# A two-layer graph attention kernel: query and key transfers joined, division by the row sums moved to O^T, one GpSimd norm a step earlier

## The chip, the core and the metric

The kernel runs on one core of one Trainium2 chip. A core has five engines that each work through their own instruction list in order and meet only at semaphores: TensorE (PE, matrix products and transposes), VectorE (DVE), ScalarE (ACT), GpSimd (POOL) and SyncE (SP, which issues the DMA transfers here). The metric is the time of one execution on the device in microseconds (us).

## What is computed

The reference takes `x` (16 batches of 512 rows of 256 numbers) and a 0/1 adjacency matrix `adj` (512 x 512) that all batches share. Layer 1 is graph attention with 8 heads of 32 columns, a residual and a layer norm; layer 2 is a one-head graph attention on its output, with a residual and a norm again:

```
q, k, v = split_heads(h @ W.T + b)                     # 8 heads of 32 columns
scores  = where(adj == 0, -inf, q @ k^T * 32**-0.5)     # 512 x 512 per head
out     = softmax(scores) @ v                          # heads joined, then @ Wo.T + bo
x       = layernorm(x + out)
h       = x @ W                                        # 128 columns
e       = leaky_relu(h @ a0 + (h @ a1)^T, 0.2) - 1e9 * (1 - adj)
x       = layernorm(x + concat(softmax(e) @ h, h))
```

The softmax of layer 1 divides each row of exponentials by its sum. The rows are queries, so the division may be made before the product with V or after it.

## The kernel before

All data of a batch stays in SBUF; HBM sees one load of `x_in` and one store of `z` per batch. The work of one batch of layer 1 is cut into U = 16 steps. Step u handles one head (u mod 8) for one half of the queries (256 rows, as two tiles s = 0, 1 of 128). Layer 2 of the batch before, the projections of the next batch, and the last norms of the batch before that are spread over the same 16 steps by four small tables (`pe_step`, `act_step`, `dve_step`, `pool_step`), which say at which step each engine emits what. The order on each engine is thus written out by hand. Batches 0, 1, 15 and the tail after batch 15 are unrolled; batches 2 to 14 are a loop.

One step u of layer 1 goes like this:

- PE, `scores` (L347): the 128 x 512 scores of step u+4 (SCORE_LEAD), two tiles. One product gives full precision: `q_stack` and `k_stack` hold, on 96 partitions, three blocks of 32 rows (high and low parts of q and k).
- DVE, `mask` (L733): adds the mask and takes the row minimum, for step u+3 (LEAD), tile 0 and then tile 1; the sign of q is turned, so the minimum is the maximum.
- ACT, `exponential` (L589): exp of step u+2 (EXP_LEAD), with the row sums into `den`.
- DVE, `reciprocal` (L739): 1/den of step u+1 (NORM_LEAD), between the two masks.
- POOL, `normalize` (L941): multiplies the 128 x 512 probabilities of step u+1 by it, two tiles.
- PE, `probs_transposed` (L354): eight 128 x 128 transposes of the probabilities of step u into PSUM (`pt_bank`); ACT (`pt_first`, L595) and DVE (`pt_second`, L744) copy one tile each into `pt`. The next step's transposes wait for these copies.

Every four steps `pv_quad` (L369) multiplies the transposed probabilities of four heads with V into `o_bank`, which holds O^T (128 rows of head columns, 256 queries). One step later ACT copies it rounded into `ot_hi` (L613) and DVE the rest into `ot_lo` (L750). The quads of steps 0 to 3, 4 to 7, 8 to 11 fall into PE's steps 4, 8 and 12, the last into step 0 of the next batch, so its `ot_hi` and `ot_lo` are made in step 1, and `out_projection` (L320 to L322, tile half 1) runs in step 2, the DVE residual in step 3, the first norm's second half (POOL) after it, and the transposes of `x1` (L387) in steps 3 and 4.

The stacks: once the four tiles of q and k of the next batch are split into high and low parts (`qk_low` at DVE's steps 8 to 10), SP copies them from SBUF to SBUF into `q_stack` and `k_stack`, six DMAs of 128 KB for each of four groups g of heads (g and g+4), 24 per batch (L250). The scores of the next batch's heads 0 to 3 are PE's steps 12 to 15 and wait for group 0 to 3. In batch 0 eight of the 24 DMAs are issued by POOL.

In the texts below T0 is the start of the first of a batch's 24 stack transfers on SP, and R is the start of the scores of step 15, which need the last of them.

Of the kernel before, what the change touches and what calls it, by code (L numbers as in the profile page):

```python
# [25 lines left out]
P = 128  # L26
# [7 lines left out]
def gat_kernel(nc, x, adj, Wq, bq, Wk, bk, Wv, bv, Wo, bo, W1, a1, out):  # L34
# [16 lines left out]
    NORM_LEAD = 1  # L51
# [5 lines left out]
    with ExitStack() as ctx:  # L57
# [29 lines left out]
        q_hi = sb("q_hi", [P, C, N], F32R)  # L87
        q_lo = sb("q_lo", [P, C, N], F32R)
        k_hi = sb("k_hi", [P, C, N], F32R)
        k_lo = sb("k_lo", [P, C, N], F32R)  # L90
        q_stack = sb("q_stack", [3 * DH, H, N], F32R)
        k_stack = sb("k_stack", [3 * DH, H, N], F32R)
# [4 lines left out]
        den = sb("den", [P, RING, 2])  # L97
        rden = sb("rden", [P, RING, 2])
        pt = sb("pt", [P, PT_RING, T, HALF])
        ot_hi = sb("ot_hi", [P, C, N], F32R)  # L100
# [67 lines left out]
        pool_stacked = [sem(f"pool_stacked{g}") for g in range(G)]  # L168
# [7 lines left out]
        normed = sem("normed")  # L176
# [3 lines left out]
        pv_done = sem("pv_done")  # L180
        ot_hi_done = sem("ot_hi_done")
# [54 lines left out]
        Q_ROWS = (q_stack, (q_hi, q_hi, q_lo))  # L236
        K_ROWS = (k_stack, (k_hi, k_lo, k_hi))

        def wait_stacks(eng, g, batches_stacked):

            wait(eng, stacked[g], (6 * batches_stacked - 2) * 16)
            if isinstance(batches_stacked, int) and batches_stacked == 1:
                eng.wait_ge(pool_stacked[g], 2 * 16)

        def stack_rows(eng, g, stack, parts, rows, done):

            for r in rows:
                part = parts[r]
# [8 lines left out]
        def _(sp):  # L257
# [18 lines left out]
            def stack(a, g):  # L276
# [4 lines left out]
                stack_rows(sp, g, *Q_ROWS, (0, 1, 2), stacked)  # L281
                stack_rows(sp, g, *K_ROWS, (0, 1, 2), stacked)

# [3 lines left out]
            for g in range(G):  # L287
                stack_rows(sp, g, *Q_ROWS, (0, 1, 2), stacked)
                stack_rows(sp, g, *K_ROWS, (2,), stacked)

# [20 lines left out]
        def _(pe):  # L311
# [28 lines left out]
            def scores(g, u, batch, s):  # L340
# [6 lines left out]
                nc.tensor.matmul(s_bank[:, s, :], q_stack[:, head, q_tile], k_stack[:, head, :],  # L347
                                 start=True, stop=True).then_inc(scores_done, 1)

            def probs_transposed(g, u, s):  # L350
                wait(pe, normed, 2 * g + s + 1)
# [220 lines left out]
        def _(act):  # L572
# [34 lines left out]
            def ot_high(b, quad_of_batch):  # L607
# [3 lines left out]
                if quad == 0:  # L611
                    wait(act, wo_done, 2 * (b - 1) + half + 1)
# [460 lines left out]
```

## Time and profile before

| | us |
|---|---|
| median of 3 runs | 1012.01 |
| lowest, highest | 1008.99, 1012.15 |
| the profiled execution | 1009.82 |
| its span, first to last instruction | 1008.0 |

| engine | busy us | share |
|---|---|---|
| PE | 886.1 | 88% |
| DVE | 782.6 | 78% |
| ACT | 752.5 | 75% |
| POOL | 681.0 | 68% |

The profile page gives busy time per engine, the span in 40 slices, the chain of work that ended last followed back from the end, and the costliest groups of instructions. The trace behind it answers more closely: every instruction in order of time with what it waited for, the chain piece by piece, and busy times in stretches. From batch 3 to batch 14 each batch takes 58.6 to 58.9 us from R to R, so one batch, the one from R at 438.84 us to R at 497.48 us, stands for fourteen (batches 1 to 14); its share of the time is what counts. A busy PE is not a PE at its peak, since matrix products are pipelined and their ends modelled.

### The profile page before, as it was taken

Reading aid. Unit: us, or ns where it says so; the run is one execution under the profiler, and the core shown is the slowest. Engines: PE = TensorE matmul, PEld = TensorE weight load, DVE = VectorE, ACT = ScalarE, POOL = GpSimd, SP = SyncE. Lnnn points to the kernel's source line nnn. Section 1 sums busy time; section 2 is a strip of 40 time slices with the busy share of each in tenths; the row PEclk is TensorE's granted clock in tenths of the full one; section 3 lists DMA queues with packets and bytes.
Section 4 is the critical chain, followed back from the end, with each engine's and each line's share of the span. In section 5 each row is a group of like instructions: output and inputs, shape, how many; then the busy total and the mean of one; then the engine's idle time right before and its main releaser. Section 6 shows DMA issues by size and latency. Waiting matters only on the chain.

```text
span 1008.0 us, 25692 instructions
## 1 busy us (share of the span) xinstructions
PE 886.1 (88%) x7184; PEld 712.3 (71%) x7184; DVE 782.6 (78%) x2264; ACT 752.5 (75%) x1829; POOL 681.0 (68%) x1022
## 2 busy tenths in 40 slices
PE   5798979899898998989999898989989898998863
PEld 4475867777777776777777677777777677777653
DVE  4677777978878887887888788787978878797733
ACT  2666967869688796968779696877969687795923
POOL 2536658677676867767686776768677676867834
PEclk9798999999999999999999999999999999999877
DMA  6323141403315140331514033151503315150000
GB/s 182 89 56 72 33 116 44 111 15 85 81 42 125 42 112 13 88 79 42 125 42 114 12 90 76 42 125 42 118 10 92 72 42 125 42 120 6 22 21 21
DMA packets 50256, 70.14 MB, mean 70 GB/s; under 512 B 7345, under 2 KB 25393, under 8 KB 50225
## 3 DMA queue, kind: packets, MB, share of 16 engines
q1 hardware_dynamic: 49840, 68.71, 27.1%
q0 software_dynamic: 384, 1.05, 0.5%
q8 instruction: 15, 0.25, 0.1%
q14 instruction: 17, 0.13, 0.0%
HBM read 11.01 MB, written 8.39 MB: 19 GB/s over the span
## 4 chain that ended last, share of the span: by engine, by line
PE 36%; SPq 22%; issue 13%; POOL 11%; ACT 7%; DVE 5%; DMA 5%; POOLq 1%; DVEq 0%; ACTq 0%
SPq L250 22%; PE o_bank L369 9%; PE pt_bank L354 8%; PE s_bank L347 5%; POOL probs L941 4%; DMA k_stack<-k_hi 4%; PE m L399 3%; ACT probs L589 3%; PE m L482 3%; POOL rstd L951 2%; PE m L320 2%; PE m L322 2%; PE m L321 2%; DVE xt_lo L713 1%; DVE k_lo L718 1%
## 5 line engine op out<-in xcount | busy, mean ns | idle before, releaser
L941 POOL TENSOR_SCALAR probs<-probs,rden 128x512 f32<-128x512 f32 x512 | 373.6, 742 | 218.8 <-DVE rden L739 214.6
L733 DVE CUSTOM_DVE_ANT_0 probs<-s_bank,mask 128x512 f32<-128x512 f32 x512 | 348.8, 682 | 88.0 <-PE s_bank L347 79.3
L589 ACT ACTIVATE probs<-probs,row_min 128x512 f32<-128x512 f32 x512 | 371.1, 741 | 13.3 <-DVE row_min L733 13.3
L354 PE MATMUL pt_bank<-ident,probs 128*128 128x128 f32 x2048 | 282.6, 278 | 19.8 <-POOL probs L941 10.5
L354 PEld LDWEIGHTS pt_bank<-ident,probs 128*128 128x128 f32 x2048 | 235.7, 143 | 47.5 <-POOL probs L941 24.0
L347 PE MATMUL s_bank<-k_stack,q_stack 96*128 96x512 f32 x512 | 197.1, 458 | 68.8 <-DMA k_stack<-k_hi 60.9
L595 ACT COPY pt<-pt_bank 128x512 f32<-128x512 f32 x256 | 153.1, 598 | 136.1 <-PE pt_bank L354 136.1
L744 DVE COPY pt<-pt_bank 128x512 f32<-128x512 f32 x256 | 175.4, 685 | 22.2 <-PE pt_bank L354 21.5
L347 PEld LDWEIGHTS s_bank<-k_stack,q_stack 96*128 96x128 f32 x512 | 82.9, 193 | 122.0 <-issue 79.0
L369 PE MATMUL o_bank<-pt,v_heads 128*32 128x256 f32 x2048 | 124.5, 384 | 0.0
L975 POOL TENSOR_TENSOR edge<-edge,p1t 128x512 f32<-128x512 f32 x64 | 83.3, 1303 | 46.0 <-ACT p1t L604 45.9
L589 ACT ACTIVATION_READ_ACCUMULATOR probs<-probs,row_min 128x1 f32 x512 | 108.8, 212 | 0.0
L369 PEld LDWEIGHTS o_bank<-pt,v_heads 128*32 128x32 f32 x2048 | 60.1, 110 | 44.5 <-issue 11.3
L773 DVE CUSTOM_DVE_ANT_0 edge<-edge,mask 128x512 f32<-128x512 f32 x64 | 57.3, 899 | 13.3 <-POOL edge L975 13.3
L399 PEld LDWEIGHTS m<-h,p1t 128*128 128x128 f32 x512 | 63.5, 196 | 4.9 <-ACT p1t L691 2.0
L399 PE MATMUL m<-h,p1t 128*128 128x128 f32 x512 | 64.3, 280 | 1.4 <-ACT p1t L691 1.4
L739 DVE RECIPROCAL rden<-den 128x2 f32<-128x2 f32 x256 | 41.3, 161 | 28.6 <-ACT probs L589 26.5
L320 PE MATMUL m<-xt_hi,qkv_hi 128*128 128x512 f32 x128 | 52.5, 410 | 4.7 <-DVE xt_lo L713 4.7
L691 ACT COPY p1t<-m 128x512 f32<-128x512 f32 x64 | 36.2, 589 | 23.1 <-PE m L393 23.1
L322 PE MATMUL m<-xt_hi,qkv_lo 128*128 128x512 f32 x128 | 50.6, 395 | 0.0
L321 PE MATMUL m<-xt_lo,qkv_hi 128*128 128x512 f32 x128 | 50.6, 395 | 0.0
L951 POOL TENSOR_TENSOR rstd<-var_eps,neg_half 128x2 f32<-128x2 f32 x64 | 44.9, 702 | 5.3
(85 smaller groups left out, 1432.0 us busy)
## 6 DMA issues: line engine op xcount, KB each, us to landing
q_stack<-q_hi SPq DMA_DIRECT2D x128, 128.0 KB, 2.3
k_stack<-k_hi SPq DMA_DIRECT2D x124, 128.0 KB, 2.3
x_in<-in_x_dram SPq DMA_DIRECT2D x16, 512.0 KB, 3.5
q_stack<-q_lo SPq DMA_DIRECT2D x64, 128.0 KB, 2.3
out_dram<-z SPq DMA_DIRECT2D x16, 512.0 KB, 3.0
k_stack<-k_lo SPq DMA_DIRECT2D x60, 128.0 KB, 2.3
probs<-in_adj_dram SPq DMA_DIRECT2D x1, 1024.0 KB, 6.7
k_stack<-k_hi POOLq DMA_DIRECT2D x4, 128.0 KB, 4.9
```

The lines of the kernel that those rows point to most:

```text
L250: eng.dma_start(stack[DH * r:DH * (r + 1), g:H:G, :].bitcast(F32), part[DH * g:DH * (g + 1), :, :].bitcast(F32)).then_inc(done[g], 16)
L320: nc.tensor.matmul(dst, hi_w, hi_x, start=first, stop=False)
L347: nc.tensor.matmul(s_bank[:, s, :], q_stack[:, head, q_tile], k_stack[:, head, :], start=True, stop=True).then_inc(scores_done, 1)
L354: mm = nc.tensor.transpose(pt_bank[:, s, kt, :], probs[:, u % RING, s, kt * P:(kt + 1) * P], ident[:, :])
L369: mm = nc.tensor.matmul(o_bank[DH * k:DH * (k + 1), 0:HALF], v_heads[:, kt, head * DH:(head + 1) * DH], pt[:, (u + k) % PT_RING, kt, :], s ...
L399: mm = nc.tensor.matmul(bank[:, i * P:(i + 1) * P], p1t[:, 2 * half + i, kt * P:(kt + 1) * P], h[:, kt, 0:O1], start=(kt == 0), stop=(kt = ...
L589: nc.scalar.activation(p, p, ACT.Exp, bias=row_min[:, u % RING, s:s + 1], scale=-1.0, accum_out=den[:, u % RING, s:s + 1]).then_inc(exp_do ...
L595: nc.scalar.copy(pt[:, u % PT_RING, :, 0:P], pt_bank[:, 0, :, :]).then_inc(pt0_done, 1)
L733: nc.vector.tensor_tensor_reduce(probs[:, u % RING, s, :], s_bank[:, s, :], mask0[:, 2 * (u // H) + s, :], 1.0, TOP, ALU.add, ALU.min, row ...
L744: nc.vector.tensor_copy(pt[:, u % PT_RING, :, P:2 * P], pt_bank[:, 1, :, :]).then_inc(pt1_done, 1)
L941: nc.gpsimd.tensor_scalar(p, p, rden[:, u % RING, s:s + 1], 1.0, ALU.mult, ALU.mult).then_inc(normed, 1)
L975: nc.gpsimd.tensor_tensor(edge[:, t, :], edge[:, t, :], edge_relu[:, t, :], ALU.subtract).then_inc(leaky_done, 1)
```

## The change

- The high and low parts of q and k become one tensor `qk` in the order q_lo, q_hi, k_hi, k_lo, and the two stacks one tensor `qk_stack`. A block of 32 rows then needs the pairs (q_lo, k_hi), (q_hi, k_hi), (q_hi, k_lo), each one DMA of 256 KB: 12 per batch where there were 24, all on SP. POOL's eight in batch 0 go.
- `normalize` goes; the transposes wait for the exponentials themselves. The row sums of four heads are collected in `den`; one reciprocal per quad (128 x 8) replaces four; POOL spreads each to 32 columns (`rden_expand`, 2 x 128 x 128); PE turns these with two transposes into the free half of `o_bank`, ahead of the quad's products.
- After the quad ACT copies the turned factors to SBUF (`factor_copy`, in the place of `ot_high`), DVE multiplies O^T by them (`ot_scale`, in the place of `ot_low`), and POOL makes `ot_hi` and `ot_lo` from the result (`ot_split`, new, at POOL's steps 1, 5, 9, 13).
- On POOL the first norm's first half moves from step 1 to step 0, and `x_bo0` from step 0 to step 2.

```diff
-        q_stack = sb("q_stack", [3 * DH, H, N], F32R)
-        k_stack = sb("k_stack", [3 * DH, H, N], F32R)
+        qk = sb("qk", [P, 4, C, N], F32R)
+        q_lo, q_hi, k_hi, k_lo = (qk[:, i, :, :] for i in range(4))
+        qk_stack = sb("qk_stack", [3 * DH, G, 2, C, N], F32R)
...
-                eng.dma_start(stack[DH * r:DH * (r + 1), g:H:G, :].bitcast(F32),
-                              part[DH * g:DH * (g + 1), :, :].bitcast(F32)).then_inc(done[g], 16)
+        Q_LO_K_HI, Q_HI_K_HI, Q_HI_K_LO = slice(0, 3, 2), slice(1, 3, 1), slice(1, 4, 2)
+
+        def stack_heads(eng, g):
+            for r, parts in enumerate((Q_LO_K_HI, Q_HI_K_HI, Q_HI_K_LO)):
+                eng.dma_start(qk_stack[DH * r:DH * (r + 1), g, :, :, :].bitcast(F32).rearrange("p m c n -> p m (c n)"),
+                              qk[DH * g:DH * (g + 1), parts, :, :].bitcast(F32).rearrange("p m c n -> p m (c n)")
+                              ).then_inc(stacked[g], 16)
...
             def probs_transposed(g, u, s):
-                wait(pe, normed, 2 * g + s + 1)
+                wait(pe, exp_done, 2 * g + s + 1)
...
-                wait(pe, ot_lo_done, 4 * b + quad_of_batch)
+                wait(pe, ot_scaled, 4 * b + quad_of_batch)
+                wait(pe, rden_spread, 4 * b + quad_of_batch + 1)
+                for s in range(2):
+                    nc.tensor.transpose(o_bank[:, HALF + s * P:HALF + (s + 1) * P],
+                                        rden_wide[:, quad_of_batch % 2, s, :, :].rearrange("p g d -> p (g d)"), ident[:, :])
...
-                nc.scalar.copy(ot_hi[:, quad, half * HALF:(half + 1) * HALF], o_bank[:, 0:HALF]
-                               ).then_inc(ot_hi_done, 1)
+            def factor_copy(b, quad_of_batch):
                 wait(act, pv_done, T * b + quad_of_batch + 1)
+                wait(act, ot_scaled, T * b + quad_of_batch)
+                nc.scalar.copy(ot_factor[:, :], o_bank[:, HALF:N]).then_inc(factor_copied, 1)
...
+            def ot_scale(b, quad_of_batch):
+                wait(dve, factor_copied, T * b + quad_of_batch + 1)
+                wait(dve, ot_lo_done, T * b + quad_of_batch)
+                nc.vector.tensor_tensor(ot[:, :], o_bank[:, 0:HALF], ot_factor[:, :], ALU.mult
+                                        ).then_inc(ot_scaled, 1)
...
-                    if has_main and (u + NORM_LEAD < U or has_next):
-                        reciprocal(g + NORM_LEAD, (u + NORM_LEAD) % U)
+                    if has_main and u % G == G - EXP_LEAD:
+                        reciprocal(b, u // G)
...
-            def normalize(g, u):
...
+            def rden_expand(b, quad_of_batch):
+                wait(pool, pv_done, T * b + quad_of_batch - 1)
+                wait_apart(pool, pool_passed, rden_done, T * b + quad_of_batch + 1)
+                for s in range(2):
+                    op = nc.gpsimd.tensor_scalar(rden_wide[:, quad_of_batch % 2, s, :, :],
+                                                 rden[:, quad_of_batch % 2, s, :, None].broadcast_to([P, G, DH]),
+                                                 1.0, 1.0, ALU.mult, ALU.mult)
+                op.then_inc(rden_spread, 1)
+
+            def ot_split(b, quad_of_batch):
...
+                wait_apart(pool, pool_passed, ot_scaled, T * b + quad_of_batch + 1)
+                nc.gpsimd.tensor_scalar(ot_hi[:, quad, cols], ot[:, :], 1.0, 1.0, ALU.mult, ALU.mult
+                                        ).then_inc(ot_hi_done, 1)
+                wait(pool, ot_hi_done, T * b + quad_of_batch + 1)
+                nc.gpsimd.tensor_tensor(ot_lo[:, quad, cols], ot[:, :], ot_hi[:, quad, cols].bitcast(F32), ALU.subtract
+                                        ).then_inc(ot_lo_done, 1)
...
-                "x_bo0": 0, "v2": 1, "norm0": 1, "late_norm0": 2, "norm1": 3, "x_bo1": 4,
+                "x_bo0": 2, "v2": 1, "norm0": 0, "late_norm0": 2, "norm1": 3, "x_bo1": 4,
```

Three places show what this moves; each list is an engine's instructions in the loop over batches, with what an instruction waits for in brackets. First SP, the transfers of one group of heads, before:

```order
L216 ISA [waits qk_lo_done,qk_hi_done]
L250 DMA q_stack<-q_hi 32x2x512 [waits scores_done]
L250 DMA q_stack<-q_hi 32x2x512
L250 DMA q_stack<-q_lo 32x2x512
L250 DMA k_stack<-k_hi 32x2x512
L250 DMA k_stack<-k_lo 32x2x512
L250 DMA k_stack<-k_hi 32x2x512
L216 ISA [waits qk_lo_done,qk_hi_done]
```

and after:

```order
L216 ISA [waits qk_lo_done,qk_hi_done]
L244 DMA qk_stack<-qk 32x2x1024 [waits scores_done]
L244 DMA qk_stack<-qk 32x2048
L244 DMA qk_stack<-qk 32x2x1024
L216 ISA [waits qk_lo_done,qk_hi_done]
```

The last row of each list already belongs to the next group: six transfers of 32 x 2 x 512 numbers became three of 32 x 2 x 1024 (the middle one, whose pair lies side by side, as 32 x 2048).

Then POOL from its step 1 on (before) and across steps 0 to 2 (after). `x` with `y`, `neg_mean`, `rstd` is the first norm, `v_heads` the copy of V; before:

```order
L216 ISA
L951 TENSOR_TENSOR rstd<-var_eps,neg_half 128x2 [waits norm_small]
L216 REGISTER_ALU
L222 REGISTER_ALU [waits z_left_done]
L961 TENSOR_SCALAR x<-y,neg_mean,rstd 128x256 [waits norm_small]
L961 TENSOR_SCALAR x<-y,neg_mean,rstd 128x256
L216 ISA
L222 REGISTER_ALU [waits v_new_done]
L934 TENSOR_SCALAR v_heads<-v_new 128x4x64 [waits pv_done]
L222 REGISTER_ALU
L941 TENSOR_SCALAR probs<-probs,rden 128x512 [waits rden_done]
L941 TENSOR_SCALAR probs<-probs,rden 128x512
```

and after:

```order
L222 REGISTER_ALU [waits z_left_done]
L962 TENSOR_SCALAR x<-y,neg_mean,rstd 128x256 [waits norm_small]
L962 TENSOR_SCALAR x<-y,neg_mean,rstd 128x256
L222 REGISTER_ALU
L939 TENSOR_SCALAR ot_hi<-ot 128x256 [waits ot_scaled]
L942 TENSOR_TENSOR ot_lo<-ot,ot_hi 128x256 [waits ot_hi_done]
L216 ISA
L921 TENSOR_SCALAR v_heads<-v_new 128x4x64 [waits pv_done,v_new_done]
L216 ISA
L222 REGISTER_ALU [waits pv_done]
L928 TENSOR_SCALAR rden_wide<-rden 128x128 [waits rden_done]
L928 TENSOR_SCALAR rden_wide<-rden 128x128
```

The pair `probs` that PE's next transposes wait for stood behind the norm and `v_heads`; now no `probs` row is left, the norm stands ahead, and the two rows that split O^T come between it and `v_heads`.

Last PE, in step 0, around the quad of products into `o_bank`, before:

```order
L354 MATMUL pt_bank<-ident,probs 128x128 [waits pt1_done,normed]
L354 MATMUL pt_bank<-ident,probs 128x128 x3
L216 ISA
L216 ISA [waits pt1_done,pt0_done]
L369 MATMUL o_bank<-pt,v_heads 32x256 [waits ot_lo_done]
L369 MATMUL o_bank<-pt,v_heads 32x256 x15
L216 ISA
L347 MATMUL s_bank<-k_stack,q_stack 128x512 [waits masked]
L216 REGISTER_ALU
L347 MATMUL s_bank<-k_stack,q_stack 128x512 [waits masked]
```

and after:

```order
L347 MATMUL pt_bank<-ident,probs 128x128 [waits pt1_done,exp_done]
L347 MATMUL pt_bank<-ident,probs 128x128 x3
L216 ISA
L216 ISA [waits pt1_done,pt0_done]
L216 REGISTER_ALU [waits ot_scaled]
L361 MATMUL o_bank<-ident,rden_wide 128x128 [waits rden_spread]
L361 MATMUL o_bank<-ident,rden_wide 128x128
L366 MATMUL o_bank<-pt,v_heads 32x256 x16
L216 ISA
L340 MATMUL s_bank<-qk_stack 128x512 [waits masked]
L216 REGISTER_ALU
L340 MATMUL s_bank<-qk_stack 128x512 [waits masked]
```

The transposes wait for `exp_done` in the place of `normed`, two transposes of `rden_wide` stand ahead of the quad, and the quad waits for `ot_scaled` and `rden_spread` where it waited for `ot_lo_done`.

## Rows read from the trace of the kernel before

**Rows 1.** The page: shares of the chain that ended last, by engine.

```profile
PE 36%; SPq 22%; issue 13%; POOL 11%; ACT 7%; DVE 5%; DMA 5%; POOLq 1%; DVEq 0%; ACTq 0%
```

**Rows 2.** Busy times in stretches: us; PE, PEld, DVE, ACT, POOL; clock, DMA, GB/s.

```profile
438.84:458.90 20.06, 18.45 (x168) 14.31 (x169) 15.22 (x49) 10.85 (x29) 14.37 (x27) 1.00 0.00 1
458.90:479.88 20.98, 20.60 (x156) 16.98 (x155) 16.99 (x46) 19.26 (x45) 16.04 (x23) 1.00 0.15 50
479.88:497.48 17.60, 15.68 (x128) 13.18 (x128) 15.57 (x47) 16.01 (x41) 11.87 (x15) 0.92 0.77 179
```

**Rows 3.** The chain in one batch: start, length, what.

```profile
438.84 0.72 PE s_bank L347 x2
...
462.35 0.87 PE pt_bank L354 x8
...
479.88 0.62 SPq L250
...
495.04 2.31 DMA k_stack<-k_hi
497.48 0.96 PE s_bank L347 x2
```

**Rows 4.** Stretches: load of x; stack transfers queued up in the prologue.

```profile
462.80:463.80 1.00, 1.00 (x9) 0.91 (x8) 0.58 (x3) 1.00 (x4) 1.00 (x3) 1.00 0.98 347
...
22.00:24.00 2.00, 0.00 (x0) 0.00 (x0) 0.00 (x0) 0.00 (x0) 0.02 (x1) 0.89 0.96 194
...
30.00:32.00 2.00, 1.07 (x3) 0.44 (x2) 1.31 (x4) 0.86 (x3) 0.00 (x0) 0.50 1.07 241
```

**Rows 5.** Line L250 on SP: ns of one issue, min/median/max.

```profile
L250 SPq DMA_DIRECT2D q_stack<-q_hi x128: 585/598/1855, 16.9 to 903.3; - x128
```

**Rows 6.** Timeline of PE and DVE, steps 13 to 15: start, length, [idle before].

```profile
493.56 0.73 PE L347 MATMUL s_bank<-k_stack,q_stack 96*128 96x512 f32 x2 [1.72 <-DMA k_stack<-k_hi]
...
491.52 0.17 DVE L739 RECIPROCAL rden<-den 128x2 f32<-128x2 f32 x1 [0.29 <-ACT probs L589]
...
494.19 0.69 DVE L744 COPY pt<-pt_bank 128x512 f32<-128x512 f32 x1
```

**Rows 7.** The chain in step 4 of the same batch.

```profile
454.04 0.70 POOL probs L941
454.78 0.66 PE pt_bank L354 x4
...
456.10 1.86 PE o_bank L369 x32
```

**Rows 8.** Timeline, steps 1 to 3, all engines.

```profile
448.71 0.41 DVE L750 TENSOR_TENSOR ot_lo<-o_bank,ot_hi 128x256 fp32r<-128x256 f32 x1
...
450.64 0.19 PEld L320 LDWEIGHTS m<-wo_hi,ot_hi 128*128 128x128 f32 x1
...
452.40 0.69 DVE L759 TENSOR_TENSOR y<-m,x_bo 128x512 f32<-128x512 f32 x1
...
454.14 0.69 DVE L744 COPY pt<-pt_bank 128x512 f32<-128x512 f32 x1
```

**Rows 9.** Groups by line: count, busy us, mean ns, idle before.

```profile
L975 POOL TENSOR_TENSOR edge<-edge,p1t 128x512 f32<-128x512 f32 x64 | 83.3, 1303 | 46.0 <-ACT p1t L604 45.9
...
L739 DVE RECIPROCAL rden<-den 128x2 f32<-128x2 f32 x256 | 41.3, 161 | 28.6 <-ACT probs L589 26.5
...
L934 POOL TENSOR_SCALAR v_heads<-v_new 128x256 f32<-128x256 f32 x64 | 25.7, 403 | 1.3
```

**Rows 10.** Timeline of the prologue and batch 0: PE, SP.

```profile
33.59 1.22 PE L347 MATMUL s_bank<-k_stack,q_stack 96*128 96x512 f32 x2 [0.81 <-DMA k_stack<-k_hi]
...
16.92 1.38 SPq L250 DMA_DIRECT2D q_stack<-q_hi  x2
...
47.35 0.39 SPq L295 DMA_DIRECT2D x_in<-in_x_dram  x1
```

**Rows 11.** Stretch of batch 15, steps 5 to 11; columns as rows 2.

```profile
928.60:949.20 20.60, 17.83 (x129) 13.31 (x128) 16.63 (x49) 19.35 (x47) 18.50 (x26) 0.90 0.08 26
```

More of the change, by code:

```diff
@@ L175, in gat_kernel @@
         rden_done = sem("rden_done")
[L176 removed]
+        rden_spread = sem("rden_spread")
         turned = sem("turned")
@@ L234, in batches @@
             iteration(B, has_next=False, has_main=False, has_prev=True, has_late=True)
-        Q_ROWS = (q_stack, (q_hi, q_hi, q_lo))
-        K_ROWS = (k_stack, (k_hi, k_lo, k_hi))
         def wait_stacks(eng, g, batches_stacked):
[L241 to L248, printed above, removed]
-                eng.dma_start(stack[DH * r:DH * (r + 1), g:H:G, :].bitcast(F32),
-                              part[DH * g:DH * (g + 1), :, :].bitcast(F32)).then_inc(done[g], 16)
+            wait(eng, stacked[g], 3 * 16 * batches_stacked)
+        Q_LO_K_HI, Q_HI_K_HI, Q_HI_K_LO = slice(0, 3, 2), slice(1, 3, 1), slice(1, 4, 2)
[4 more added lines that the diff above has]
+                              ).then_inc(stacked[g], 16)
         block = ctx.enter_context(nc.Block())
@@ L744, in pt_second @@
                 nc.vector.tensor_copy(pt[:, u % PT_RING, :, P:2 * P], pt_bank[:, 1, :, :]).then_inc(pt1_done, 1)
-            def ot_low(b, quad_of_batch):
-                half, quad = divmod(quad_of_batch, C)
-                wait(dve, ot_hi_done, 4 * b + quad_of_batch + 1)
-                cols = slice(half * HALF, (half + 1) * HALF)
-                nc.vector.tensor_tensor(ot_lo[:, quad, cols], o_bank[:, 0:HALF], ot_hi[:, quad, cols].bitcast(F32),
-                                        ALU.subtract).then_inc(ot_lo_done, 1)
+            def ot_scale(b, quad_of_batch):
[3 more added lines that the diff above has]
+                                        ).then_inc(ot_scaled, 1)
             def residual(b, half):
@@ L840, in _ @@
                     mask(g, g, s)
-            for g in range(NORM_LEAD):
-                reciprocal(g, g)
             dve_step = {
@@ L986, in _ @@
             pool.wait_ge(s_o_bias, 16)
-            for g in range(NORM_LEAD):
-                normalize(g, g)
             v_keep(0, 0)
@@ L1038, in iteration @@
                     g = U * b + u
-                    if has_main and (u + NORM_LEAD < U or has_next):
-                        normalize(g + NORM_LEAD, (u + NORM_LEAD) % U)
+                    if has_main and u % G == 1 and u > 1:
+                        ot_split(b, u // G - 1)
+                    if has_prev and u == 1:
+                        ot_split(c, T - 1)
+                    if has_main and u % G == G - EXP_LEAD:
+                        rden_expand(b, u // G)
                     beside(u)
```

57 lines of the change are left out of this document (24 added, 33 removed).

## The prediction

> **What bounds the kernel now.** First the chain of waits as a whole: PE holds 36% of it, SP's queue 22% and POOL 11% [rows 1]. No engine owns the end, so I went on to one batch of the steady part in that chain. It runs from R at 438.84 us (the scores of step 15, which need the last stack transfer) to R at 497.48, 58.64 us [rows 3]. It falls into two stretches, and the reader is to see in them two different limits.
>
> From R to T0 (41.04 us, 438.84 to 479.88) PE is busy 18.45 of 20.06 us and then 20.60 of 20.98 [rows 2]: this stretch is near what PE has to do. ACT is nearly as full in its second half, 19.26 of 20.98. The hole is in steps 1 to 4: the chain stands on POOL's `probs` at 454.04, and the transposes of step 4 start on its two ends, 454.78 and one more tile later, so that the quad of products comes at 456.10 [rows 7].
>
> From T0 to R (17.60 us) PE is busy 15.68 at a granted clock of 0.92, and the DMA share is 0.77 [rows 2]. Here the chain is SP's queue: 24 issues from 479.88 to the last at 495.04, which lands 2.31 us later, and the scores of step 15 start on it at 497.48 [rows 3]; step 14's scores waited 1.72 us for their group too [rows 6]. One issue takes 0.60 us [rows 5], with a register wait between groups 0.66 (15.16 / 23). So the stretch is set by the number of issues, as long as the data keeps up.
>
> All sums below are made against the profiled execution, 1009.82 us (span 1008.0 and 1.8 around it); the median of the runs shown is 2.2 us above it, which is the spread of the runs.
>
> **The stack transfers.** 24 issues become 12 of twice the size. The data stays: 24 x 131,072 bytes = 3.146 MB. If an issue of the new shape takes 0.60 again, issuing ends after 7.2 us and the data is late next. How fast can it go? Where such transfers had queued up in the prologue, with nothing but SP's own left, the engines were full (share 1.07) and moved 241 GB/s; beside POOL's transfers they were as full (0.96) and moved 194 [rows 4]. Those are the two ends. At 241 the data takes 13.05 us; in front of and behind it stays what a single transfer has beside its own data, 2.31 - 0.131/0.241 = 1.77 us, and 0.13 to the scores (497.48 - 497.35, the landing). That is T0 + 14.95. At 194 it is 16.2 + 1.9 = T0 + 18.1, no gain. I take 241, since these transfers are SP's alone.
>
> A rule of the Trainium skill speaks against more: its page "SBUF — State Buffer", section "Door 1: The DMA port swizzle", says that a transfer's bandwidth follows from how many of 16 ports its partitions reach, and that 32 partitions reach only eight. The trace agrees in kind: the load of x, on 128 partitions, moved 347 GB/s at a share of 0.98 [rows 4], the 32-partition stacks 241 at most. The page's figure for half the ports would be some 218 GB/s, an estimate from its 435; the rows went above it.
>
> With the transfers out of the way, what is late next? The last scores stand behind the second half of step 15's transposes, and these behind DVE's copy of step 14, which starts at 494.19 [rows 6], T0 + 14.31, and takes 0.69. In front of it DVE does the residual and the moments, and the reciprocal that waited 0.29 for ACT at 491.52 [rows 6]; the one of step 14 is among the four per batch that stay, so I leave that time as it is. Half of eight transposes (0.87 us [rows 3]) is 0.44, so the scores come at T0 + 15.4, with a hand-off 15.5. That is later than 14.95, so DVE decides and not the DMA: 17.60 becomes 15.5, **-2.1 us**. The ends: +0.5 (194 GB/s) and -2.65 (DMA alone).
>
> **The division.** Gone are 512 POOL instructions between exp and transposes. What this is worth is read where POOL was waited for, in step 4. Without POOL the first tile's transposes start earlier; the second tile's still wait for DVE's copy of step 3 (454.14 + 0.69 = 454.83 [rows 8]), because DVE stands in one row from step 1 to here: ot_low at 448.71, the residual at 452.40, the copy at 454.14. So they end at 455.35 with a hand-off, and the quad starts 0.75 earlier than 456.10. Added on PE are two transposes per quad, 0.22 at 0.11 each; three of the four quads of a batch (steps 0, 4, 8) lie in this stretch, all on the path: +0.66. (The fourth, step 12, moves step 13 by 0.22 and is hidden behind DVE's step 14.) DVE does 64 reciprocals for 256, at 161 ns each and with 28.6 us of idle before them in all [rows 9]; twelve a batch are 1.9 us busy, but mostly beside waits that stay, and I credit 0.3. Sum **-0.4 us** a batch. ACT's and DVE's work on O^T keeps its size and its place (128 x 256 from PSUM), so I cost it at nothing; it is covered by the same order as before.
>
> **The new split on POOL.** O^T now goes ACT, DVE, POOL, PE. In step 1 DVE's product ends where ot_low ended, 448.71 + 0.41 = 449.12. POOL needs a 128 x 256 copy, 0.40 [rows 9], and a subtraction, half of the 1.30 us of a 128 x 512 one [rows 9]: 450.17, and three hand-offs. PE takes its output projection at 450.64 [rows 8], behind the scores, so some 0.15 each is covered. If the cover is gone, each tenth goes into the residual at 452.40, DVE's row and the quad. Behind `ot_split` on POOL stand the copy of V and the spreading of rden, needed only in steps 4 and later; the norm that moves to step 0 has left the place ahead of it. The x_bo that moves to step 2 must be done before SP's load of x, and POOL has the time of the normalisations for it.
>
> **The ends.** Batch 0: the last scores came at 33.59, with the first issue at 16.92 [rows 10]; 12 transfers from there are done by 16.92 + 14.95 = 31.9, -1.7. Its x load started only at 47.35 [rows 10], since x_bo stood between normalisations on POOL; without them PE gets x steps earlier, credited 1.6 (0 to 3). Its own stacking -2.1. Together -5.4. Batch 15: in steps 5 to 11 POOL stands in the chain, but ACT is busy 19.35 of 20.60 us [rows 11], so at most 1.25 can go; the tail pays the split uncovered, 0.40 + 0.65 and hand-offs. Taken as nothing.
>
> **Sum.** 14 batches x (2.1 + 0.4) = 35.0, and 5.4: 40.4. 1009.8 - 40.4 = **969 us**.
>
> **Rivals.** (a) The joined transfers run slower than 241, half way to the slow row, 218 GB/s: 14.4 us of data, the scores at T0 + 16.3, 1.3 saved: 14 x 1.7 + 4.6 = 28 off, 981 us. For it: the slow row; against: that row had POOL's transfers beside. It is also what the skill's eight ports would give. (b) Without POOL the whole of steps 0 to 4 closes up: the copies, masks and left outputs on DVE turn out to have been late because of POOL, and the stretch R to T0 loses 2.5 instead of 0.4 (PE's free time in it is 1.99 us by rows 2, the rest the clock and modelled ends): 14 x 4.6 + 5.4 = 70 off, 940 us. For it: POOL's 11% of the chain; against: DVE's row in rows 8. (c) The split comes 1 us late: the residual and all behind it moves by that much: 14 x 1.5 + 5.4 = 26 off, 983. (d) Slower: the new form, with two runs of 4 KB apart on a partition, moves less than 193 GB/s. There the gains of the rest are used up (T0 to R 0.6 longer than now); at 150 GB/s the data takes 21.0 us, the scores come at T0 + 22.9, 5.3 later: 14 x 4.9 and 5.3, less 3.3, is 71 more, 1080 us. Against: the bytes of a run double, and no row with runs of 1 KB or 2 KB shows less than 194 when the engines are full. (e) The change does not do what it says: a joined transfer takes twice the issue time, and the 24 slots are still there: only 14 x 0.4 and 3.3 go, 1001 us. For it: the issue time of one shape says nothing of another.
>
> **Chances.** Forecast (958 to 980) 0.50; (a) 0.13; (b) 0.20; (c) 0.09; (d) 0.05; (e) 0.03. A change of 0.3%, 3 us, is about what can be told from none here. Cases (a), (b), (c) and (e) are faster; between (d) and (e) lies a strip of no change, 0.02. So faster 0.93, same 0.02, slower 0.05. The range leaves out (d), (e) and the deeper half of (b): 938 to 992.
>
> **What would show it.** The stretch T0 to R at 15.5 us, with 12 issues of about 0.6 and the last scores waiting for DVE's copy or the transposes, and not for a DMA; if they wait for the DMA, its GB/s in that stretch says which of 241 and 218 is right. The clock of that stretch above 0.92. R to T0 at 40.6: the quad of step 4 released by DVE, not by POOL. The output projection of step 2 not waiting for POOL's ot_lo. Wrong would be: PE waiting for POOL in steps 2 to 4, R to T0 under 39.5, or issues over 1 us each.

## The result and the profile after

The changed kernel takes 995.93 us at the median (994.95 to 996.38, four runs), beside 1010.6 for the kernel before on the same chip: a ratio of 0.9854, 95% interval 0.9832 to 0.9876. It is faster by 1.5%. The forecast of 969 and its range, 938 to 992, both lie below it: a third of the gain came.

The page's shares of the chain that ended last, by engine, in the changed kernel:

```profile
PE 54%; DMA 14%; SPq 9%; issue 7%; ACT 7%; DVE 6%; POOL 1%; DVEq 0%; ACTq 0%; POOLq 0%
```

Against [rows 1], POOL is gone (11% to 1%), SP's queue has fallen from 22% to 9%, and DMA has risen from 5% to 14%. Of the two waits that the change aimed at, POOL's is gone, and SP's issues have given way to the data itself. What they were worth is read in one batch, here with R at 429.77, T0 at 470.97 and the next R at 487.90. Busy times in its three stretches, then the middle of the last alone, while transfers are queued up (columns as rows 2):

```profile
429.77:449.90 20.13, 18.66 (x172) 14.76 (x173) 14.96 (x45) 11.29 (x30) 9.49 (x19) 1.00 0.00 0
449.90:470.97 21.07, 20.85 (x159) 17.34 (x158) 16.58 (x42) 19.39 (x46) 10.17 (x18) 1.00 0.14 50
470.97:487.90 16.93, 14.43 (x129) 12.24 (x128) 14.99 (x43) 15.76 (x42) 6.05 (x11) 1.00 0.87 186
473.00:486.00 13.00, 11.50 (x107) 9.59 (x106) 11.14 (x33) 11.83 (x32) 5.28 (x10) 1.00 0.99 211
```

T0 to R took 16.93 us instead of 17.60 [rows 2]; R to T0 took 41.20 instead of 41.04, although POOL is busy 19.66 us there for 30.41. The last row says why T0 to R gained so little: the 16 DMA engines are full (share 0.99) and move 211 GB/s. The chain in that stretch (start, length, what):

```profile
473.13 1.13 SPq L244
...
475.58 5.10 DMA qk_stack<-qk
...
480.82 0.74 PE s_bank L340 x2
...
483.16 4.61 DMA qk_stack<-qk
...
487.90 0.73 PE s_bank L340 x2
```

The chain runs through transfers of 4.6 to 5.1 us, where [rows 3] had SP's issues and a last landing of 2.31. The timeline of PE says the same of the scores of steps 13, 14 and 15:

```profile
480.82 0.73 PE L340 MATMUL s_bank<-qk_stack 96*128 96x512 f32 x2 [0.20 <-DMA qk_stack<-qk]
484.43 0.72 PE L340 MATMUL s_bank<-qk_stack 96*128 96x512 f32 x2 [1.30 <-DMA qk_stack<-qk]
487.90 0.73 PE L340 MATMUL s_bank<-qk_stack 96*128 96x512 f32 x2 [1.00 <-DMA qk_stack<-qk]
```

And the issues (ns of one, min/median/max; then us to landing):

```profile
L244 SPq DMA_DIRECT2D qk_stack<-qk x192: 585/1139/1486, 16.2 to 890.2; - x192
...
DMA to landing us min/median/max: 3.1/4.9/5.6
```

The first three issues of a batch take 0.62 us at the median, nearly as before [rows 5]. Once transfers are queued up SP is held at each issue, 1.0 to 1.5 us (1.14 is the median of all): the transfers now pace the issues and not the other way round.

Where the 13.6 us of the two profiled spans came from: 12 batches of 58.69 to 58.15 us on the mean give 6.6 (batches 3 to 14); batch 1 (59.36 to 55.46) 3.9, batch 0 (51.43 to 49.95) 1.5, batch 2 (59.66 to 58.64) 1.0; the prologue 0.4 and the tail 0.2. Most of the saving in batch 1 is a disturbance in the profile of before, where one issue took 1.95 us, the scores of step 15 waited 3.26 us for their data, and T0 to R took 20.88; a comparable one fell into batches 2 and 3 of the kernel with the division alone (below).

### The profile page after: what moved, and what is told of

The parts are those of the page before. It is cut to its first block, busy times and chain, and to the rows that moved or that the text cites. A ratio compares the mean times of both kernels' runs of the same rounds, so it can differ in the third digit from the quotient of the medians.

```text
span 994.4 us, 25216 instructions
## 1 busy us (share of the span) xinstructions
PE 885.9 (89%) x7312; PEld 723.4 (73%) x7312; DVE 756.9 (76%) x2072; ACT 749.3 (75%) x1829; POOL 413.3 (42%) x758
## 4 chain that ended last, share of the span: by engine, by line
PE 54%; DMA 14%; SPq 9%; issue 7%; ACT 7%; DVE 6%; POOL 1%; DVEq 0%; ACTq 0%; POOLq 0%
DMA qk_stack<-qk 14%; PE pt_bank L347 10%; PE s_bank L340 9%; SPq L244 9%; PE o_bank L366 9%; PE m L396 6%; PE m L313 4%; ACT probs L586 4%; PE m L315 4%; PE m L314 4%; PE m L479 3%; PE m L486 1%; DVE xt_lo L705 1%; PE o_bank L361 1%; DVE probs L725 1%
## 5 line engine op out<-in xcount | busy, mean ns | idle before, releaser
L725 DVE CUSTOM_DVE_ANT_0 probs<-s_bank,mask 128x512 f32<-128x512 f32 x512 | 336.1, 685 | 85.7 <-PE s_bank L340 83.9
L347 PE MATMUL pt_bank<-ident,probs 128*128 128x128 f32 x2048 | 274.5, 275 | 17.5 <-DVE pt L738 9.7
L340 PE MATMUL s_bank<-qk_stack 96*128 96x512 f32 x512 | 194.6, 454 | 57.9 <-DMA qk_stack<-qk 50.1
L340 PEld LDWEIGHTS s_bank<-qk_stack 96*128 96x128 f32 x512 | 81.8, 192 | 109.4 <-DVE row_min L725 52.2
L939 POOL TENSOR_SCALAR ot_hi<-ot 128x256 fp32r<-128x256 f32 x64 | 25.9, 405 | 319.6 <-DVE ot L743 319.6
L962 POOL TENSOR_SCALAR x<-y,neg_mean,rstd 128x256 f32<-128x256 f32 x64 | 35.0, 554 | 71.9 <-DVE z L781 68.2
L766 DVE CUSTOM_DVE_ANT_0 edge<-edge,mask 128x512 f32<-128x512 f32 x64 | 49.0, 768 | 13.2 <-POOL edge L976 13.2
L710 DVE SCALAR_TENSOR_TENSOR qk<-m,bias_q,qk 128x512 fp32r<-128x512 f32 x32 | 24.0, 751 | 43.1 <-ACT qk L580 43.1
```

What stands on the lines that cost most here:

```text
L340: nc.tensor.matmul(s_bank[:, s, :], qk_stack[:, head % G, 0, head // G, q_tile], qk_stack[:, head % G, 1, head // G, :], start=True, stop= ...
L347: mm = nc.tensor.transpose(pt_bank[:, s, kt, :], probs[:, u % RING, s, kt * P:(kt + 1) * P], ident[:, :])
L725: nc.vector.tensor_tensor_reduce(probs[:, u % RING, s, :], s_bank[:, s, :], mask0[:, 2 * (u // H) + s, :], 1.0, TOP, ALU.add, ALU.min, row ...
```

## The experiments

Each ratio is to the kernel before in the same rounds. The rounds ran on several chips, where the kernel before took 1010.1 to 1011.6 us, so small differences between rows are read from the ratios and the last two columns. T0 to R and R to T0 are means of 11 batches of the profiled execution, us.

| run | median us | ratio (95%) | T0 to R | R to T0 |
|---|---|---|---|---|
| before (beside the changed kernel) | 1010.6 | 1 | 17.60 | 41.08 |
| changed kernel | 995.93 | 0.9854 (0.9832 to 0.9876) | 16.94 | 41.20 |
| joined_only | 997.24 | 0.9861 (0.9839 to 0.9882) | 16.92 | 41.23 |
| division_alone | 1007.45 | 0.9975 (0.9957 to 0.9993) | 17.60 | 41.09 |
| division_only | 999.90 | 0.9891 (0.9864 to 0.9918) | 17.13 | 41.09 |
| norm_back | 1013.39 | 1.0042 (1.0026 to 1.0058) | 16.96 | 42.34 |
| no_turn | 986.26 | 0.9768 (0.9749 to 0.9788) | 16.94 | 40.53 |
| moments_late | 994.22 | 0.9837 (0.9818 to 0.9856) | 16.94 | 41.15 |
| recip_late | 996.67 | 0.9875 (0.9855 to 0.9894) | 16.95 | 41.26 |
| row_opened | 984.44 | 0.9747 (0.9732 to 0.9761) | 16.93 | 40.52 |
| alternate | 1020.85 | 1.0094 (1.0075 to 1.0113) | 18.43 | 41.30 |
| groups_in_turn | 987.95 | 0.9782 (0.9765 to 0.9798) | 16.46 | 41.21 |
| runs_2kb | 998.67 | 0.9868 (0.9845 to 0.9891) | 16.99 | 41.21 |
| tile0_first | 975.12 | 0.9633 (0.9616 to 0.9650) | (R to R 57.22) | |
| combined | 945.46 | 0.9359 (0.9341 to 0.9378) | (R to R 55.43) | |

For division_alone the R to T0 is that of its undisturbed batches, 41.06 to 41.17.

### Which part of the change gained

**joined_only.** The kernel before with `stack_heads` and `qk_stack` alone.

```diff
-                stack_rows(sp, g, *Q_ROWS, (0, 1, 2), stacked)
-                stack_rows(sp, g, *K_ROWS, (0, 1, 2), stacked)
+                stack_heads(sp, g)
```

> The kernel before with the joined transfers alone (12 per batch, all issued by SP); the division stays on the probabilities and GpSimd's order is as before. If the gain measured is that of the transfers, the stretch from the first transfer (T0) to the scores of step 15 (R) takes 16.95 us as in the changed kernel (17.60 before), the rest of a batch its 41.04: 13 x 0.65 = 8.5 us and 2 to 5 in the first two batches, so 997 to 1000 us. If the gain came with the division, which frees GpSimd, it stays at 1006 to 1010 us.

997.24 us: the whole gain of the change, within the intervals. The shares of its chain are

```profile
PE 49%; DMA 15%; POOL 11%; issue 9%; SPq 9%; DVE 4%; ACT 3%; POOLq 1%; DVEq 0%; ACTq 0%
```

POOL still holds 11% here, and the kernel is as fast as the one where it holds 1%. A share of the chain says who was waited for last, not what would be saved. R to T0 grows by 0.15 here, without the division: the first issue of the joined form comes 2.40 us after step 10's first transposes instead of 2.27, so 0.13 of it is only where T0 stands.

**division_only** and **division_alone.** The first is the changed kernel with 24 transfers in its own layout; the second has the stacks of the kernel before as well.

```diff
-            for r, parts in enumerate((Q_LO_K_HI, Q_HI_K_HI, Q_HI_K_LO)):
...
+            for m in range(2):
+                for r in range(3):
+                    eng.dma_start(qk_stack[DH * r:DH * (r + 1), g, m, :, :].bitcast(F32),
+                                  qk[DH * g:DH * (g + 1), PARTS[m][r], :, :].bitcast(F32)).then_inc(stacked[g], 16)
```

> The changed kernel with each joined transfer sent as its two halves, 24 of 128 KB per batch, all issued by SP. If the division gains nothing in the steady part, because DVE's row of copies, masks and left outputs stands right behind GpSimd, R to T0 takes 41.2 us and T0 to R 17.6 again: 1005 to 1010 us. If GpSimd's share of the chain (11%) was worth what the chain said, R to T0 is under 40.5 and the time is 996 to 1000 us.

The time, 999.90, looked like the rival's, but R to T0 stood at 41.09: the gain was in T0 to R, where the division does nothing. The issues of this layout come 0.64 us apart for 0.66 (23 of them in 14.7 us for 15.2). So 0.47 of the 0.66 us by which T0 to R fell came with the new layout of 24 transfers, and halving their number added 0.19: what the halving spared in issues, the data took.

> The kernel before with the division moved and GpSimd's new order, and with its own stacks: q_stack and k_stack, 24 transfers of 128 KB per batch, eight of the first batch's issued by GpSimd. The run with the joined tile but 24 transfers came to 999.9 us, with issues 0.64 us apart for 0.66 and T0 to R in 17.13 us for 17.60. If that gain came from the new layout of the stacks (each transfer one run on a partition), this kernel has 17.60 and 41.1 us and takes 1006 to 1010 us. If it came with the division, T0 to R is 17.1 us here too and the time is 998 to 1002 us.

The first theory: with the old stacks T0 to R is 17.60 again. Its two stretches in one batch:

```profile
437.76:478.81 41.05, 39.35 (x328) 31.95 (x329) 31.40 (x86) 30.04 (x74) 19.65 (x36) 1.00 0.08 26
478.81:496.43 17.62, 14.49 (x130) 12.37 (x129) 15.13 (x43) 16.46 (x43) 6.03 (x11) 1.00 0.77 179
```

The division is worth nothing in the steady part (58.69 us a batch beside 58.68); what its ratio has below 1 lies in the first batches and the tail. The granted clock in T0 to R is 1.00 (2.4 GHz throughout) where it was 0.92 before [rows 2], at the same 17.6 us: the clock cost nothing there.

**norm_back.** GpSimd's order of before in the changed kernel.

```diff
-                "x_bo0": 2, "v2": 1, "norm0": 0, "late_norm0": 2, "norm1": 3, "x_bo1": 4,
+                "x_bo0": 0, "v2": 1, "norm0": 1, "late_norm0": 2, "norm1": 3, "x_bo1": 4,
```

> The changed kernel with GpSimd's order of before: the first norm in step 1, x_bo in step 0. Theory: with the normalisations gone GpSimd has room, and the move is worth nothing: 994 to 998 us, steps as in the changed kernel. Rival: the first norm then stands behind the split of O^T, and TensorE's turning of x1 in step 3 waits for it; R to T0 41.5 to 42.2, 1000 to 1011 us.

The rival, and a little more than it said: 17 us lost, nearly all of it in step 4 (5.82 us instead of 4.66, 14 times). There PE's turning of x1 waits for POOL:

```profile
456.60 0.66 PE L384 MATMUL m<-ident,x 128*128 128x128 f32 x4 [0.93 <-POOL x L962]
```

With the split of O^T on POOL in step 1, a norm of the same step stands behind it. The third part of the change keeps the second from costing 17 us; what it would do in the kernel before, no run shows.

### Where the division's gain went

**no_turn.** The two transposes of the divisors in `pv_quad` are left out after the first quad.

```diff
-                for s in range(2):
+                for s in range(2 if isinstance(b, int) and b == 0 and quad_of_batch == 0 else 0):
```

> The changed kernel without the two turned divisors of a quad on TensorE, but for the very first quad: O^T is multiplied by that quad's divisors throughout. It shows what TensorE's addition costs. Theory (the forecast's term of 0.66 us a batch): the three quads in steps 0, 4 and 8 pay 0.22 us each on the path, so R to T0 falls from 41.20 to about 40.5 and the time to 985 to 988 us. Rival: TensorE waits for DVE and ACT behind steps 0 and 4 anyway, so only step 8 pays: R to T0 40.9 to 41.2, 991 to 997 us.

The theory: R to T0 40.53, 0.67 less, and steps 0, 4 and 8 are 0.21, 0.23 and 0.22 shorter. So the rest of the division, POOL's absence and the fewer reciprocals, is worth 0.68 us a batch (41.08, and 0.13 for T0's place, less 40.53), and PE's added transposes take 0.67 of it back. Step by step, 0.36 of the 0.68 lies in steps 0 to 4 and 0.27 in steps 5 to 9. In step 4 of the changed kernel the second tile's transposes wait, where POOL was waited for, for ACT's exponentials and DVE's copy, which end together, at 446.11 and 446.10:

```profile
446.25 0.63 PE L347 MATMUL pt_bank<-ident,probs 128*128 128x128 f32 x4 [0.40 <-ACT probs L586]
...
445.41 0.69 DVE L738 COPY pt<-pt_bank 128x512 f32<-128x512 f32 x1
...
445.92 0.19 ACT L586 ACTIVATION_READ_ACCUMULATOR probs<-probs,row_min 128x1 f32 x1
```

**moments_late, recip_late, row_opened.** The statistics of the second left output in step 5, the reciprocal behind the copy of step 2, and both.

```diff
-                "left0": 0, "left1": 1, "residual1": 3, "moments1": 3,
+                "left0": 0, "left1": 1, "left1_moments": 5, "residual1": 3, "moments1": 3,
...
-                    if has_main and u % G == G - EXP_LEAD:
-                        reciprocal(b, u // G)
                     if has_main and (u + LEAD < U or has_next):
                         mask(g + LEAD, (u + LEAD) % U, 1)
                     beside(u)
                     if has_main:
                         pt_second(b, u)
...
+                    if has_main and u % G == G - EXP_LEAD:
+                        reciprocal(b, u // G)
```

> The changed kernel with the row statistics of the second left output (2 BATCH_NORM_STATS2 and 2 AGGREGATE, 1.17 us on DVE) moved from step 1 to step 5. Theory: from step 1 to step 4 DVE's row sets the end, so copies, masks and residual come up to 1.17 us earlier; TensorE's idle time there is 1.47 us, so R to T0 falls from 41.20 to 40.1 to 40.9 and the time to 980 to 992 us. Rival: TensorE's own work sets this stretch (20.85 of 21.07 us busy behind it), or step 5 pays it back; then 994 to 998 us.

The time lies in the rival's range, and the theory failed by its size: 0.05 us a batch of 0.3 to 1.1. The reason is not the rival's. DVE's row did open, as its timeline shows, and then waited for ACT:

```profile
441.24 0.20 DVE L732 RECIPROCAL rden<-den 128x8 f32<-128x8 f32 x1 [0.24 <-ACT probs L586]
441.51 0.69 DVE L725 CUSTOM_DVE_ANT_0 probs<-s_bank,mask 128x512 f32<-128x512 f32 x1
```

The reciprocal needs all four heads' sums and stands between the two masks of step 2, so the second mask came late, and PE's scores behind it:

```profile
442.26 0.50 PE L340 MATMUL s_bank<-qk_stack 96*128 96x512 f32 x1 [0.70 <-DVE row_min L725]
```

> The changed kernel with the row statistics of the second left output in step 5 (as in the run before) and DVE's reciprocal of a quad behind its copy of that step instead of between the two masks. In the run with the statistics alone DVE waited there 0.24 us for ACT's exponentials and the second scores of step 2 came 0.70 us late. Theory: the row then closes up by 0.3 to 0.9 us per batch in steps 2 to 4: 982 to 991 us. Rival: TensorE's own work and ACT's row set steps 1 to 4; the saving stays under 0.2 us, 992 to 996 us.

0.68 us a batch and 984.44 us, in the theory's range.

> The changed kernel with DVE's reciprocal of a quad moved behind its copy of that step, and the statistics of the left output left in step 1. Both together took R to T0 from 41.20 to 40.52, the statistics alone to 41.15. Theory: two rows stand side by side in steps 1 and 2, DVE's own (left output with its statistics, copy, masks) and ACT's (copies, exponentials, then DVE's reciprocal that waits for them); taking away one alone gives little: 41.0 to 41.2, 992 to 997 us. Rival: the reciprocal in the middle of the masks is the whole of it: 40.5 to 40.7, 984 to 988 us.

The first theory: alone it gives nothing (41.26). PE's waits from R to T0 (what, for whom: us in total, times, longest), in the changed kernel

```profile
PE pt_bank L347 <- DVE pt L738: 0.7, 1, 0.7
PE pt_bank L347 <- ACT probs L586: 0.4, 1, 0.4
...
PE s_bank L340 <- DVE row_min L725: 0.4, 2, 0.2
```

and with both moved:

```profile
PE pt_bank L347 <- DVE pt L738: 0.5, 1, 0.5
...
PE s_bank L340 <- DVE row_min L725: 0.2, 1, 0.2
```

1.5 us of waits became 0.7. Two rows of equal length, DVE's own and ACT's with the reciprocal at its end, met in step 2; each was hidden by the other.

### What holds the transfers at 211 GB/s

**alternate.** Heads of a quad in the order 0, 2, 1, 3, and the transfers of two groups in turn.

```diff
+    SLOT = (0, 2, 1, 3)
...
+            low, high = SLOT[2 * pair:2 * pair + 2]
...
+            for i in range(3):
+                for g, r in ((low, i), (high, (i + 0) % 3)):
...
```

> The changed kernel, but the four heads of a quad are taken in the order 0, 2, 1, 3 and the 12 transfers go out in pairs whose sources lie on partitions 0 to 63 and on 64 to 127 in turn. Theory: a queue of transfers that all read one half of the partitions is held at about 211 GB/s by that half, and where the source changes half (260 GB/s in the window 480 to 482 us) both halves work; then the rate is 260 to 340 GB/s over the whole stretch, and R comes when TensorE lets it, T0 + 15.9: 13 x 1.0 and 1 in batch 0, 980 to 984 us. Rival: the rate belongs to transfers of this shape or to SP's queue, whatever their order; then 211 GB/s again, T0 to R 16.9, 994 to 998 us.

Neither: the rate rose a little and the time got worse by 25 us. Stretches from 2 us after T0 (484.77) on:

```profile
487.00:489.00 2.00, 2.00 (x20) 2.00 (x19) 2.00 (x7) 2.00 (x6) 2.00 (x2) 1.00 1.16 291
489.00:491.00 2.00, 2.00 (x33) 1.24 (x35) 2.00 (x6) 2.00 (x7) 0.41 (x1) 1.00 0.89 180
491.00:493.00 2.00, 0.40 (x8) 0.00 (x0) 0.24 (x1) 0.94 (x4) 0.00 (x0) 1.00 1.02 219
493.00:495.00 2.00, 1.86 (x14) 1.73 (x15) 1.16 (x3) 0.59 (x1) 0.00 (x0) 1.00 1.05 223
```

Only the first change of half gave a peak. And the groups now land in pairs, the first with the second: the scores of step 12 wait 1.74 us for a group that used to be there, and those of step 14 wait 2.12 for the last data.

```profile
493.14 0.73 PE L345 MATMUL s_bank<-qk_stack 96*128 96x512 f32 x2 [1.74 <-DMA qk_stack<-qk]
500.50 0.72 PE L345 MATMUL s_bank<-qk_stack 96*128 96x512 f32 x2 [2.12 <-DMA qk_stack<-qk]
```

**groups_in_turn.** The same order of heads, each group's three transfers together.

```diff
-                stack_heads(sp, g)
+                stack_heads(sp, SLOT[g])
```

> The changed kernel with the heads of a quad taken in the order 0, 2, 1, 3, so that the four groups of three transfers read partitions 0-31, 64-95, 32-63, 96-127; no alternation inside a group. In the changed kernel the one change of half gave about 310 GB/s for one us, and alternating inside pairs gave such a peak once and 215 on the mean, but landed the first group 2 us too late. Theory: each change of half gives some 110 KB, three instead of one: data done 1.0 us earlier, T0 to R 16.0, 981 to 986 us. Rival: the peak is no matter of the halves; T0 to R 16.9, 994 to 998 us.

The theory in kind, half its size: T0 to R 16.46, 0.48 less, and the time between the two ranges. With transfers queued up the rate is 225 for 211,

```profile
468.00:481.00 13.00, 11.82 (x109) 9.83 (x107) 11.12 (x33) 11.81 (x32) 5.27 (x10) 1.00 1.00 225
```

and in slices of one us it is 295, 262 and 283 where a group begins in the other half, with slices of 168 to 188 near them. In the changed kernel one slice stands out, 315 at its one change of half, 480 to 481; the four before and the three behind it lie between 197 and 205.

**runs_2kb.** Q, K and stacks laid out by tile first: the runs of two of the three blocks are 2 KB as before the change.

```diff
-        qk = sb("qk", [P, 4, C, N], F32R)
-        qk_stack = sb("qk_stack", [3 * DH, G, 2, C, N], F32R)
+        qk = sb("qk", [P, C, 4, N], F32R)
+        qk_stack = sb("qk_stack", [3 * DH, G, C, 2, N], F32R)
```

> The changed kernel with Q, K and the stacks laid out by tile first, so that the runs of the joined transfers on a partition are 2 KB in blocks 0 and 2 and 4 KB in block 1 (4 KB, 8 KB, 4 KB in the changed kernel); 12 transfers of 256 KB as before. The row on which the forecast rested, 241 GB/s, was of 2 KB runs in the prologue, where TensorE, ACT and DVE did little. Theory: the size of the runs makes the difference (a 2 KB packet took 141 ns there, a 4 KB one 299 here); then the full engines move 228 to 241 GB/s, the data is done at T0 + 15.0 to 15.6, DVE's copy of step 14 decides, and R comes at T0 + 15.6 to 15.9: 13 x 1.0 to 1.3, 978 to 984 us. Rival: the other engines' traffic in the steady part, or 256 KB in one transfer, holds the rate at 211 whatever the runs; T0 to R 16.9, 994 to 998 us.

The rival: 211 again, at a share of 0.98,

```profile
474.00:487.00 13.00, 11.50 (x107) 9.60 (x106) 11.19 (x33) 11.84 (x32) 5.24 (x10) 1.00 0.98 211
```

so the length of the runs is not it. Nor are the other engines: in the prologue of the changed kernel, with PE busy 3.76 of 12.50 us, its joined transfers moved 213:

```profile
18.50:31.00 12.50, 3.76 (x8) 1.50 (x6) 5.67 (x26) 3.04 (x8) 1.20 (x3) 0.64 1.00 213
```

The 241 of [rows 4] is no accident of one window: division_alone, with the same stacks, moves 241 again from 27.00 to 31.00 us. What still sets it apart is the size of a transfer, 128 KB, and the order of the blocks in the queue, with the partitions they are written to (two of SP's four blocks there go to partitions 64 to 95, one of three here). Which of them makes the difference stays open: no run here sent 128 KB transfers fast enough to fill the engines in the steady part (division_only, issued at 0.64 us each, is set by its issues).

### What stands behind the DMA, and a faster kernel

**tile0_first.** Each joined transfer cut by tile of Q and K; the twelve of tile 0, which steps 12 to 15 need, go first and sooner.

```diff
+                eng.dma_start(qk_stack[DH * r:DH * (r + 1), g, :, c, :].bitcast(F32),
+                              qk[DH * g:DH * (g + 1), parts, c, :].bitcast(F32)).then_inc(stacked[c][g], 16)
...
+                wait(sp, qk_hi_done, 4 * a + 2 * c + 2)
+                wait(sp, qk_lo_done, 4 * a + 2 * c + 2)
```

> The changed kernel with each joined transfer cut by the tile of 128 columns of Q and K: 24 of 128 KB per batch, the twelve of tile 0 (heads 0 to 3, the scores of steps 12 to 15) issued as soon as that tile is done, about 4 us earlier, and the twelve of tile 1 behind them, with semaphores of their own. Theory: only the data path of 211 GB/s in front of steps 12 to 15 holds R back; with half of the data due there, and sooner, no scores wait for a DMA, R comes when TensorE lets it, 1.0 to 2.5 us earlier per batch: 961 to 984 us. Rival: another wait of the same length stands behind it (DVE's copy and moments of step 14, ACT), or what R gains the stretch behind it pays back; then 990 to 997 us. Against both: 2 KB runs and twice the issues could make the tile 1 transfers late for the next batch's steps 0 to 3, over 1000 us.

The theory: 975.12 us. No scores wait for a DMA any more. R comes 18.02 us after step 10's first transposes, for 19.34 in the changed kernel, which is T0 + 15.62 on its scale; R to R falls by 0.92. What PE waits for in steps 14 and 15 is DVE:

```profile
470.32 0.50 PE L341 MATMUL s_bank<-qk_stack 96*128 96x512 f32 x1 [0.69 <-DVE row_min L727]
472.81 0.63 PE L348 MATMUL pt_bank<-ident,probs 128*128 128x128 f32 x4 [0.68 <-DVE pt L740]
```

The first of these waits is behind the reciprocal again, that of step 14, and the second behind residual and moments. Batch 0 gains 6 us more: its first stacks leave after one tile, 0.9 us sooner, and its first R needs only half of the data (27.18 for 33.16).

**combined.** This, both moves of row_opened, and `moments0` in step 15.

```diff
-                "residual0": 14, "moments0": 14,
+                "residual0": 14, "moments0": 15,
```

> The changed kernel with the transfers of tile 0 first, the statistics of the second left output in step 5, the reciprocal behind the copy, and the first moments of y in step 15 instead of 14. In the run with tile 0 first TensorE waited in steps 14 and 15 for DVE twice, 0.69 and 0.68 us, behind the reciprocal and behind residual and moments. Theory: the gains lie in different stretches and add up: 975.1 - 11.5, and 0.3 to 1.2 us a batch more from step 14: 946 to 960 us. Rival: they meet the same row of ACT or TensorE, and the sum stays at 963 to 972 us.

945.46 us, ratio 0.9359: 5.0% under the changed kernel, and just under the theory's range. A batch takes 1.79 us less than in tile0_first: 0.66 in steps 0 to 4, as in row_opened, and 1.09 in steps 14 and 15, where the moments and the reciprocal both moved and no run separates them. One batch:

```profile
404.19:440.51 36.32, 35.00 (x306) 28.12 (x305) 29.02 (x85) 28.54 (x71) 17.87 (x35) 1.00 0.08 29
440.51:459.60 19.09, 19.00 (x155) 15.85 (x154) 16.76 (x47) 17.93 (x45) 8.04 (x13) 1.00 0.71 165
```

PE is busy 54.00 of 55.41 us: by the profile, what is left is nearly all TensorE's own work.

## Why the prediction was wrong, step by step

- **What bounds the kernel: right.** SP's issues bounded T0 to R, and with half of them the data bounds it. The data had stood close behind: the 24 issues of division_only already gave 17.13, the 12 of the changed kernel 16.94.
- **"I take 241, since these transfers are SP's alone": this step failed.** The row was of 128 KB transfers, the change makes 256 KB, and these moved 211. With 211 the same sum, 3.146 MB in 14.9 us and 1.9 around it, gives T0 + 16.8, and 16.94 was measured. So T0 to R gained 0.66 instead of 2.1; 14 x 1.44 is 20 of the 27 us that the forecast was off. Rival (a) had the mechanism with 218 GB/s and 1.3 saved; it was the right case and still too kind. Its two bounds, 194 and 241, did hold the answer, and the middle of them was nearer than the end that I took. But the rows were no ends of what such transfers do, and "241 at most" was misread: the stretch between the two, with POOL's and SP's transfers side by side, has 273.

```profile
24.00:26.00 2.00, 0.99 (x2) 0.50 (x2) 0.04 (x1) 0.00 (x0) 0.00 (x0) 0.50 1.05 273
```

- The rule named there, the Trainium skill's "SBUF — State Buffer", "Door 1: The DMA port swizzle", was set aside because one row went above its figure. By its rule, eight ports and an estimate of 218 GB/s, the time would have been 981; the trace now agrees within 4% (211). The same page of the Trainium skill, in its section "Can I just issue two DMAs to hit both halves?", puts two transfers at once, on tiles at partitions 0 and 64, at 6% more than one. The trace is near that: groups_in_turn, whose source changes half from group to group, has 225 for 211, 7%.
- **What stands behind: right.** "DVE decides", at T0 + 15.5: tile0_first has R at 15.62 and PE waiting for DVE's copy of step 14. The changed kernel never got there.
- **The division: the cost right, the credits too large.** The turned divisors cost 0.67 of 0.66. Against that the text set 0.75 for POOL's absence and 0.3 for fewer reciprocals; the two gave 0.68 together, and no run separates them. Only 0.36 of it lies in steps 0 to 4, where the text had its 0.75; the 0.27 in steps 5 to 9 it did not foresee. 0.13 more came from where T0 stands: -0.4 became +0.12. Rival (b), that steps 0 to 4 close up without POOL, fell: in step 4 DVE's copy stood right behind, as [rows 8] spoke for, and ACT's exponentials beside it. The 0.7 us still in it wanted two moves at once (row_opened).
- **The split on POOL: right**, nothing was late; but what was written of the norm in half a sentence, that it "has left the place ahead" of the split, carried 17 us (norm_back).
- **The ends: too large.** Batch 0 and its prologue gave 1.9 of 5.4. R of its first stack came at 33.16 instead of 31.9, the same data rate; and the x load came 4 us earlier (43.36 for 47.35) and changed nothing, since R to T0 of batch 0 stayed at 32.69.
- **The signs named beforehand:** issues of 0.6 us only until the queue was full, and over 1 us behind that, which the text had named as a sign of being wrong. It looks like rival (e), twice the issue time, but the first three issues of a batch keep their 0.6, so the shape is not what makes an issue long. Then scores waiting for the DMA with 211 GB/s in the stretch, which is the branch that the text had given; the clock above 0.92 was seen (1.00) and, by division_alone, meant nothing.

In sum: 12 batches x (0.66 - 0.12) are 6.5, and 7.0 come from the first three batches and the ends, where the disturbance of before counts most: 13.5 of the 13.6 us of the profile.

## What to carry to other kernels

When a wait on the number of issues goes, the same bytes are still to be moved: take the rate from transfers of the new size, and where only another size has a row, forecast from the slower bound. A share of the chain is not a saving; look for the second row that ends just behind it, and expect single moves to give nothing until both rows are opened. And before making a late transfer faster, ask which half of it is due first: sending that part sooner gained more (21 us) than joining had (14).

## What the runs showed of the hardware

- Full DMA engines moved 211 to 213 GB/s in transfers of 256 KB from 32 partitions to 32, with runs of 4 and 8 KB or of 2 and 4 KB, beside busy engines or mostly idle ones; 241 in transfers of 128 KB in the prologues of before and division_alone. Where the source changed from partitions below 64 to those above it or back, single us rose as far as 315 (once in the changed kernel, three times in groups_in_turn; in alternate only at the first change).
- SP's issue took 0.59 us at best, 0.62 at the median of a batch's first three, and 1.0 to 1.5 once transfers had queued up: an issue time alone doesn't tell whether issuing or the data is the limit.
- The first issue of the joined form came 0.13 us later than that of the single one.
